# Attention value product as a 2x2 block product with seven multiplications in five of eight query blocks

## The edit

In blocks 2 to 6 the value product of a step is done as a 2x2 block product: the blocks are the two key tiles by the two halves of 256 queries, and the two halves of the 256 columns of the rows. Seven products of 128 columns (each three float16 matmuls, for two tiles of 128 queries) take the place of eight; their operands are sums of blocks. For the weights, ScalarE makes the high part on a fixed grid (it adds 5 into float16 and takes 5 off again), and VectorE forms three float16 sums and one in between. For the rows, four sums per pair of key tiles are made once, during block 1, and overwrite the residual rows in `xres`; the residual is read again from DRAM and the rows after attention are kept in DRAM until block 7. The epilogue adds the seven products up, h and its high part move from VectorE to ScalarE, and the pieces of the epilogue are spread over steps 2 to 15 in most blocks. The diagonal of ones is taken off the weights, no longer off the sum. The normalised rows are written in place.

```diff
-        ph = sb("ph", [P, 2, 2 * IB], F16)
-        pl = sb("pl", [P, 2, 2 * IB], F16)
-        accs = sb("accs", [P, TB, D + 1])
+        phl = sb("phl", [P, 2, 2, 2 * IB], F16)
+        accx = sb("accx", [P, AXT])
...
+        def vmix(h, u, i, part):
+
+            base = h * 4 * IB + u * 2 * IB + part * IB + i * P
+            return xr16[:, base:base + P] if isinstance(h, int) else xr16[:, bass.ds(base, P)]
...
+        T_ORDER = (1, 2, 0, 3, 4, 5, 6, 7)
+        T_STEP = tuple(NP + i for i in (0, 2, 8, 10, 12, 13, 15, 16))
+        T_FIRST = (None,) + tuple(NP + i for i in (0, 3, 8, 10, 12, 13, 15))
+        DENSE = (4, 5, 6, 8, 9, 10)
+        SPARSE = (4, 7, 9, 12, 13, 15)
+        H_AT = [DENSE if b in (0, NB - 2) else SPARSE for b in range(NB - 1)]
...
+            load_x_again(0)
+            for b in range(NB - 2):
+                sp.wait_ge(x1_kept, b + 2)
+                sp.dma_start(x1keep[b], xs.rearrange("p t d -> p (t d)")).then_inc(x1_out, 16)
+                sp.wait_ge(x1_out, 16 * (b + 1))
+                load_x_again(b + 1)
                 sp.wait_ge(epi_ok, b + 1)
                 h_transposes(b, ht_in)
...
+            def pv_mixed(b, h, u, start=False, stop=False):
+
+                pe.wait_ge(p_ok, b * NP + 2 * h + u + 1)
+                if start:
+                    pe.wait_ge(t_ok, 3)
+                else:
+                    pe.wait_ge(t_ok, h + 1)
+                j0, j1 = 2 * (2 * h + u), 2 * (2 * h + u) + 1
+                raw, mix = phl[:, u], smix[u]
+                for p in range(HP):
+                    if start:
+                        pe.wait_ge(acc_out, TB * (b - 1) + 2 * p + 2)
+                    side, main = acc[:, 2 * p, :], acc[:, 2 * p + 1, :]
+
+                    def product(a, at, v_hi, v_lo, dst, low_dst, fresh=False):
+
+                        a_hi, a_lo = (a[:, part, at * HB + p * P:at * HB + (p + 1) * P] for part in range(2))
+                        pe.matmul(dst, a_hi, v_hi, start=fresh, stop=False, skip_group_check=True)
+                        pe.matmul(low_dst, a_hi, v_lo, start=False, stop=False, skip_group_check=True)
+                        return pe.matmul(dst, a_lo, v_hi, start=False, stop=stop, skip_group_check=True)
+                    product(raw, 0, vtile(j0, -1, P + 1), vtile(j0, VLO, P), side[:, 0:P + 1], side[:, 1:P + 1], fresh=start)
+                    product(raw, 2, vtile(j1, -1, P + 1), vtile(j1, VLO, P), side[:, P + 1:2 * P + 2], side[:, P + 2:2 * P + 2])
+                    product(raw, 3, vmix(h, u, 3, 0), vmix(h, u, 3, 1), main[:, 2 * P:3 * P], main[:, 2 * P:3 * P], fresh=start)
+                    product(mix, 0, vmix(h, u, 2, 0), vmix(h, u, 2, 1), main[:, 3 * P:4 * P], main[:, 3 * P:4 * P])
+                    product(raw, 1, vmix(h, u, 0, 0), vmix(h, u, 0, 1), main[:, 0:P], main[:, 0:P])
+                    product(mix, 1, vmix(h, u, 1, 0), vmix(h, u, 1, 1), main[:, P:2 * P], main[:, P:2 * P])
+                    mm = product(mix, 2, vtile(j1, P, P + 1), vtile(j1, VLO + P, P), side[:, 2 * P + 2:CW], side[:, 2 * P + 2:CW - 1])
+                    if stop and p == 0:
+                        mm.then_inc(m_half, 1)
+                mm.then_inc(pv_ok, 1)
+
+            def attention_mixed(b):
+
+                for u in range(2):
+                    scores(b, 1, u)
+                    pv_mixed(b, 0, u, start=(u == 0))
+                with pe.Fori(1, NP // 2 - 1) as h:
+                    for u in range(2):
+                        scores(b, h + 1, u)
+                        pv_mixed(b, h, u)
+                for u in range(2):
+                    scores(b + 1, 0, u)
+                    pv_mixed(b, NP // 2 - 1, u, stop=(u == 1))
+
+            with pe.Fori(MB, NB - 1) as b:
+                attention_mixed(b)
...
+            def mix_high(i):
+
+                g = T_ORDER[i]
+                act.wait_ge(t_sum, i + 1)
+                act.wait_ge(vl_ok, g + 1)
+                act.activation(tgroup(g, 0), tsum.rearrange("p (i q c) -> p i q c", i=4, q=2), ACT.Copy).then_inc(t_hi, 1)
+
+            def grid_high(n, u):
+
+                act.wait_ge(exp_ok, n + 1)
+                act.wait_ge(pv_ok, n - 1)
+                act.activation(ph[:, u], ebuf[:, u], ACT.Identity, bias=five[:, 0:1]).then_inc(grid_ok, 1)
+                act.wait_ge(grid_ok, n - MB * NP + 1)
+                act.activation(ph[:, u], ph[:, u], ACT.Identity, bias=five[:, 1:2]).then_inc(shi_ok, 1)
+
+            def h_rows(b):
+
+                act.wait_ge(hbias_ok, b + 1)
+                for t in range(TB):
+                    ins = act.activation(rows(b)[:, t], xs[:, t], ACT.Identity, bias=hbias[:, t:t + 1], scale=rstd[:, 1, t:t + 1])
+                ins.then_inc(h_ok, 1)
+
+            def h_row_high(b):
+
+                act.wait_ge(h_ok, b + 1)
+                act.wait_ge(ht_in, b * HT + 1)
+                act.activation(hrow_hi.rearrange("p (t d) -> p t d", t=TB), rows(b), ACT.Copy).then_inc(hhi_ok, 1)
+
+            def drain_mixed(b):
+
+                act.wait_ge(epi_ok, b)
+                for p in range(HP):
+                    if p == 0:
+                        act.wait_ge(m_half, b - MB + 1)
+                    else:
+                        act.wait_ge(pv_ok, NP * (b + 1))
+                    act.activation(accx[:, 4 * HP * P + p * CW:4 * HP * P + (p + 1) * CW], acc[:, 2 * p, 0:CW], ACT.Copy).then_inc(acc_out, 1)
+                    act.activation(accx[:, p * 4 * P:(p + 1) * 4 * P], acc[:, 2 * p + 1, :], ACT.Copy).then_inc(acc_out, 1)
+
+            act.wait_ge(five_ok, 2)
+
+            def step(n):
+
+                b, jp = n // NP, n % NP
+                if n in T_STEP:
+                    mix_high(T_STEP.index(n))
+                softexp(n, n % 2)
+                if jp == 1 and b >= 2:
+                    (drain if b - 1 < MB else drain_mixed)(b - 1)
+                if MB <= b < NB - 1:
+                    grid_high(n, n % 2)
+                if b >= 1 and jp == H_AT[b - 1][3]:
+                    h_rows(b - 1)
+                    h_row_high(b - 1)
+            for n in range(NP - 1, NP + 2):
+                step(n)
             act.wait_ge(xt_lo, KD * NB)
             drain(0)
...
+            for n in range(NP + 2, NB * NP):
...
+            def drop_own(u, half):
+
+                tiles = bass.AP(phl, u * 4 * IB + half * 2 * P, [[8 * IB, P], [IB + P, 2], [1, P]])
+                return ve.tensor_tensor(tiles, tiles, bass.AP(ident, 0, [[P, P], [0, 2], [1, P]]), ALU.subtract)
...
+            def split_mixed(n, u, own=None):
+
+                slot = [phl[:, u, :, i * HB:(i + 1) * HB] for i in range(4)]
+                out = [smix[u][:, :, i * HB:(i + 1) * HB] for i in range(3)]
+                ve.wait_ge(shi_ok, n - MB * NP + 1)
+                ve.wait_ge(pv_ok, n - 1)
+                low = mixing(ve.tensor_tensor(pl[:, u], ebuf[:, u], ph[:, u], ALU.subtract))
+                ve.wait_ge(mixed, low)
+                if own is not None:
+                    ve.wait_ge(mixed, mixing(drop_own(u, own)))
+                ve.wait_ge(mixed, mixing(ve.tensor_tensor(out[0], slot[0], slot[1], ALU.subtract)))
+                s1 = mixing(ve.tensor_tensor(slot[1], slot[1], slot[3], ALU.add))
+                ve.wait_ge(mixed, s1)
+                s2 = mixing(ve.tensor_tensor(out[1], slot[1], slot[0], ALU.subtract))
+                ve.wait_ge(mixed, s2)
+                ve.tensor_tensor(out[2], slot[2], out[1], ALU.subtract).then_inc(p_ok, 1)
...
+            def add_up(b, first):
+
+                if first:
+                    ve.wait_ge(acc_out, TB * (b + 1))
+                    u2 = counted(ve.tensor_tensor(mslot(1), mside(1), mslot(1), ALU.add))
+                    ve.wait_ge(ec, u2)
+                    u3 = counted(ve.tensor_tensor(mslot(3), mslot(1), mslot(3), ALU.add))
+                    ve.wait_ge(ec, u3)
+                    u4 = counted(ve.tensor_tensor(mslot(1), mslot(1), mslot(0), ALU.add))
+                    ve.wait_ge(ec, u4)
+                    return
+                counted(ve.tensor_tensor(mslot(2), mslot(3), mslot(2), ALU.subtract))
+                c12 = counted(ve.tensor_tensor(mslot(1), mslot(1), mside(2 * P + 2), ALU.add))
+                ve.wait_ge(ec, c12 - 1)
+                c22 = counted(ve.tensor_tensor(mslot(3), mslot(3), mslot(0), ALU.add))
+                ve.wait_ge(ec, c22)
+                c11 = counted(ve.tensor_tensor(mslot(0), mside(1), mside(P + 2), ALU.add))
+                ve.wait_ge(ec, c11)
...
+            def epi_h_bias(b):
 
                 ve.wait_ge(rstd_ok, NB + 2 * b + 2)
-                for t in range(TB):
-                    ve.tensor_scalar(accs[:, t, 0:D], xtile(b)(t),
-                                     mv[:, 1, t, 0:1], rstd[:, 1, t:t + 1], ALU.subtract, ALU.mult).then_inc(ec, 1)
+                ve.scalar_tensor_tensor(out=hbias[:, :], in0=mv[:, 1, :, 0], scalar=-1.0, in1=rstd[:, 1, :],
```

(173 more changed lines are left out.)

209 lines of the change are left out of this document (96 added, 113 removed).

## The computation

```python
def attn(x, W, b):                                   # x: (1, 4096, 256)
    x_tran = jnp.matmul(x, W) + b
    weights = jnp.einsum('bsd,btd->bst', x_tran, x)
    lw = _loc_weights(4096)                          # 1 / |i - j|, 0 on the diagonal
    weights = jnp.exp(jnp.tanh(weights * lw))
    weights = weights * (1.0 - jnp.eye(4096))
    weights = weights / (jnp.sum(weights, axis=-1, keepdims=True) + EPS)
    return jnp.matmul(weights, x)

x = x + _layernorm(attn(_layernorm(x), W, b))
x = x + _layernorm(moe_ffn(_layernorm(x), ...))      # top 2 of 8 experts by the mean row, F = 1024
```

## Where the time went without the edit

| | value |
|---|---|
| median of 3 runs | 1052.32 us (1052.08 to 1053.17) |
| profiled execution | 1052.41 us, span 1050.2 us |
| PE busy | 1035.8 us (99%) |
| PEld busy | 702.7 us (67%) |
| DVE busy | 838.2 us (80%) |
| ACT busy | 522.1 us (50%) |
| POOL busy | 120.3 us (11%) |
| granted TensorE clock | 0.996 of full speed |

### Its profile

How to read it: one execution, slowest core, us unless ns; L and a number is a source line. 1 busy time by engine, 2 the same in 40 slices (tenths; PEclk the granted TensorE clock), 3 DMA queues, 4 the chain that set the end, 5 groups by cost and what they waited for, 6 DMA issues and landing times.

```text
span 1050.2 us, 22008 instructions
## 1 busy us (share of the span) xinstructions
PE 1035.8 (99%) x8129; PEld 702.7 (67%) x8129; DVE 838.2 (80%) x1314; ACT 522.1 (50%) x641; POOL 120.3 (11%) x116
## 2 busy tenths in 40 slices
PE   8999999999999999999999999999999999999998
PEld 5666666666666666666666666666667777776765
DVE  8999588578579669768758857878998898898876
ACT  5566444444443444444444444445467677677642
POOL 2223001001002002000100100105700000000000
PEclk9999999999999999999999999998999999999999
DMA  8000000000000000000000000036300000000001
GB/s 315 17 0 0 1 1 18 3 0 7 13 0 0 20 0 0 20 0 0 20 0 0 15 5 1 8 101 214 60 1 21 0 20 20 0 20 20 0 21 41
DMA packets 36747, 26.33 MB, mean 25 GB/s; under 512 B 20016, under 2 KB 36208, under 8 KB 36336
## 3 DMA queue, kind: packets, MB, share of 16 engines
q1 hardware_dynamic: 35824, 25.67, 8.3%
q10 hardware_dynamic: 896, 0.30, 0.1%
HBM read 17.54 MB, written 4.23 MB: 21 GB/s over the span
## 4 chain that ended last, share of the span: by engine, by line
PE 86%; DVE 7%; issue 3%; SPq 2%; DMA 1%; ACT 0%; POOL 0%; DVEq 0%; ACTq 0%
PE sc L558 28%; PE sc L756 14%; PE acc L570 9%; PE acc L572 9%; PE acc L574 9%; PE acc L827 4%; PE acc L829 4%; PE acc L828 4%; PE sc L547 2%; DVE htot L1229 1%; SPq L365 1%; DVE zbuf L1157 1%; DVE ph L1174 1%; DVE pl L1176 1%; PE acc L774 1%
## 5 line engine op out<-in xcount | busy, mean ns | idle before, releaser
L886 ACT ACTIVATE zbuf<-zbuf 128x1024 f32<-128x1024 f32 x128 | 135.3, 1057 | 336.3 <-DVE zbuf L1157 336.1
L1157 DVE TENSOR_TENSOR zbuf<-sc,lw 128x1024 f32<-128x1024 f32 x128 | 156.6, 1224 | 146.7 <-PE sc L558 144.7
L570 PE MATMUL acc<-vmat,ph 128*128 (+1 forms) x968 | 263.8, 272 | 2.3 <-DVE pl L1176 2.3
L572 PE MATMUL acc<-vmat,ph 128*128 (+1 forms) x968 | 264.7, 273 | 0.0
L574 PE MATMUL acc<-vmat,pl 128*128 (+1 forms) x968 | 263.0, 272 | 0.0
L1176 DVE TENSOR_TENSOR pl<-ebuf,ph 128x1024 f16<-128x1024 f32 x123 | 168.9, 1373 | 4.3
L558 PE MATMUL sc<-xtTh,xnTh 128*128 (+1 forms) x508 | 151.0, 379 | 1.1 <-DVE xnTl L1283 1.1
L558 PE MATMUL sc<-xtTl,xnTh 128*128 (+1 forms) x508 | 151.1, 379 | 0.0
L558 PE MATMUL sc<-xtTh,xnTl 128*128 (+1 forms) x508 | 151.1, 379 | 0.0
L756 PE MATMUL sc<-xtTh,vmat 128*128 (+1 forms) x512 | 141.9, 380 | 0.0
L891 ACT ACTIVATE ebuf<-zbuf 128x1024 f32<-128x1024 f32 x128 | 135.3, 1057 | 9.6
(11 more groups left out here) (250 smaller groups left out, 1652.8 us busy)
## 6 DMA issues: line engine op xcount, KB each, us to landing
xres<-in_L_attn_x_dram SPq DMA_DIRECT2D x7, 512.0 KB, 7.1
lw<-in_L_ffn_w_dram SPq DMA_DIRECT2D x14, 256.0 KB, 4.6
out_dram<-xres SPq DMA_DIRECT2D x7, 512.0 KB, 2.9
xnTh<-in_L_ffn_w_dram SPq DMA_DIRECT2D x8, 256.0 KB, 4.3
xnTl<-in_L_ffn_w_dram SPq DMA_DIRECT2D x8, 256.0 KB, 5.6
lw<-lflat SPq DMA_DIRECT2D x1, 1792.0 KB, 14.3
lw<-lflat SPq DMA_DIRECT2D x1, 1232.0 KB, 10.1
xn_f<-in_L_ffn_b_dram SPq DMA_DIRECT2D x1, 1024.0 KB, 4.9
```

Source lines behind the costliest of these rows:

```text
L570: pe.matmul(acc[:, t, 0:D + 1], ph[:, u, s * IB + t * P:s * IB + (t + 1) * P], vtile(jt, 0, D + 1), start=(start and s == 0), stop=False)
L572: pe.matmul(acc[:, t, 0:D], ph[:, u, s * IB + t * P:s * IB + (t + 1) * P], vtile(jt, VLO, D), start=False, stop=False)
L886: act.activation(zbuf[:, u], zbuf[:, u], ACT.Tanh).then_inc(tanh_ok, 1)
L1157: ve.tensor_tensor(zbuf[:, u].rearrange("p (s c) -> p s c", s=2), sc[:, u], lwpair(b, jp), ALU.mult).then_inc(z_ok, 1)
```

## On the chip

The kernel now needs 2.4% more time.

The changed kernel takes 1078.28 us (median of four executions, 1078.17 to 1078.36) against 1052.32 us: 26 us slower, ratio 1.0245 with a 95% interval of 1.0227 to 1.0263.

The account below looks back on a forecast made before the run. VectorE's lumps stalling ScalarE were to bound blocks: 16 x 4.35 + 5.3 + about 10 = 85.5 us, +17 us over five blocks, +1 us in block 1. From 1052.32 us, likeliest 1069 us, range 1034 to 1090.

Parts of the forecast that it names:

- TensorE was the limit before, and 42 narrow matmuls are faster than 24 wide ones: Value product of a step: TensorE limits before; if it stayed the limit, 80 steps would give back 28 us.
- 4.78 us: TensorE's time per changed step, read from feed-forward products of the same shape: 23 steps fill 110 us.
- The base: Block time before the change: 39 steps in 200 us, 5.13 us a step or 82.1 us a block.
- The once-a-block pieces of VectorE: VectorE's work done once a block: about 13 us, in lumps of 1 to 2.5 us, with no room left.
- ScalarE behind VectorE as the series that sets the block: In changed blocks, weighing waits behind each VectorE lump and ScalarE behind weighing; lumps stall ScalarE by length less 0.4 us.
- The sum of that series: A changed block: 16 x 4.35 + 5.3 + about 10 = 85.5 us.
- the 17 us of five blocks: Loss forecast for five blocks of 85.5 us each: +17 us.
- A float16 sum of 512 columns at 0.35 us: VectorE's four new sums per step: 0.35 us each, from float32's 0.69 us and the cast's half time per element.
- the rival with sums at 0.69 us: VectorE's float16 sums run at the float32 rate: 6.1 us a step, kernel about 1130 us, chance 0.08.
- The row mixes in block 1 and the residual through DRAM: Block 1: eight row mixes, some 24 us of VectorE into about 25 us of slack, +1 us; the residual's reload hides.
- The strongest way to the other side: Buffers two steps deep soak up VectorE's lumps, TensorE stays the limit: about 1028 us; faster overall had chance 0.27.

## Afterwards

### Why the prediction was right in its direction, short in its size and wrong in its mechanism

The main cause of the measured loss is VectorE. The change gives it four float16 sums per step, 0.46 us apart, 1.84 us in each of 80 steps. With those four sums left out, and all the rest of the change in place, the kernel took 1029.67 us (one execution); with them it took 1078.28 us. That is 48.6 us for the sums against the 22.5 us that the seven products save on TensorE, and the difference is the 26 us that the kernel lost.

How the sums cost more than they take from a free engine: a step of VectorE without epilogue work is now about 4.1 us, under TensorE's 4.95 us. But its weighing needs scores that TensorE makes only one product ahead, so VectorE cannot get far ahead. In an ordinary step it waits for the scores and its weights are ready a little early; these two together are the room for a piece of the epilogue. They were 2.15 and 1.75 us, 3.9 us in all, in the kernel before, and are 0.76 and 0.56 us, 1.3 us in all, in the changed one. A step with a piece of 2.2 us now lasts 6.3 us, and TensorE runs dry (it waited 0.47 to 0.76 us for the weights of the next step, and lost some 0.6 us more by its slow start). In the next steps VectorE waits for TensorE's scores and the loss is not won back. In the kernel before, a step of 7.46 us made TensorE wait 0.4 us. Laying the same work on more steps, in smaller pieces, gave 16.3 us back (1061.98 us) at the same busy time of VectorE, which shows that this unevenness is a large part.

Two things on other engines add to it. With TensorE's loops written out the kernel took 1066.95 us, 11.3 us less, and with ScalarE's second pass left out 1070.86 us, 7.4 us less. With both it took 1059.92 us, still 33 us above the 1026.85 us of the kernel with one pass and no sums.

Point by point:

- **TensorE was the limit before, and 42 narrow matmuls are faster than 24 wide ones.** Right. The forecast was 28 us to gain; it is 22.5 us with the sums left out. Scores and product together take 4.95 us a step, where the forecast had counted 4.78 us. The base was mis-sized too: a block took 84.3 us, and the forecast had 82.1, as it counted the steps that began in a window of 200 us. The time between two marks of the same kind, here the drains, would have shown it.
- **The once-a-block pieces of VectorE have no room left and are what costs.** Right in kind, and confirmed by the run with smaller pieces.
- **ScalarE behind VectorE as the series that sets the block** (each piece stalls ScalarE by its length less 0.4 us, and ScalarE's 4.35 us sets the other steps; 85.5 us a block). This is the step that failed. With one of ScalarE's passes left out, the kernel gained 7.4 us where this series would have given some 33. In a block of 90 us ScalarE waited 13.5 us for VectorE's weighing, and VectorE 2.2 us for ScalarE. The other steps go by TensorE's 4.95 us, and the ones with a piece by VectorE's own 6.3 us; ScalarE matters little more than where the drain stands between its passes. Its four passes took 4.41 us where they stood back to back, so their size was nearly right.
- **The sum of that series.** Its three terms, 16 steps of 4.35 us, 5.3 us and about 10 us, make 84.9 us, not 85.5; that alone would turn the 17 us of five blocks into 14. And the 17 us were counted from the base of 82.1 us a block. From the true base of 84.3 us, a block of 85.5 us would have cost 6 us in all. Blocks 2 to 6 measured 87.0 to 90.3 us each.
- **A float16 sum of 512 columns at 0.35 us.** Too low: 0.425 us each and 0.46 us from one to the next, since each waits for the last; that is 0.44 us a step for the four. The row of a float32 sum of 256 columns, 0.425 us, was the right one. A float32 sum of 512 columns takes 0.69 us, so half the columns save 0.26 us and some 0.16 us stay, and a float16 sum of 512 columns takes as long as a float32 one of 256. The Trainium skill, VectorE: DVE Perf Modes (What auto-detection actually checks), says that a two-source operation on 16-bit tensors alone goes at double rate; the trace agrees, 0.425 us against 0.69 us for 512 float32 columns. So the rival with sums at 0.69 us, and 1130 us, fell. (Its 6.1 us a step do not follow from its terms: 1.2, 1.25 and four times 0.69 us make 5.2 us, or 6.0 with the pieces of 13 us spread over 16 steps.)
- **Not foreseen: TensorE starts slowly when the weights come late.** In the loop, the first 21 matmuls of a product have register instructions between them and took about 1.8 us instead of 1.2 in the eight steps of a block in which the weights were ready 0.24 us or less before TensorE was, or after it. With the loops written out no product was slow, and the kernel took 11.3 us less. This is a loss on top of VectorE's, and it makes each late arrival cost more.
- **The row mixes in block 1 and the residual through DRAM.** Right: block 1 took 0.2 us more, where 1 us was forecast, and with the sums left out the DRAM traffic was all there and TensorE was busy for the whole block.
- **The strongest way to the other side, that two buffers soak up the pieces (1028 us).** It did not come; it is, to 2 us, the time of the kernel without the sums. With the pieces in it, each step that had one took 6.0 to 8.0 us.

That 1069 us was near 1078 us is luck in good part. The low sum and the missing slow starts made the forecast too low; the stalls of ScalarE, counted too high, and the base of a block, counted 2.2 us too short, made the forecast loss larger.

### What to carry to other kernels

Before giving an engine more work per step, read how much room it has in an ordinary step: its wait for the engine that sets the pace, and how early its result is ready. Set the largest piece that it does once in a while against these two together (3.9 us here before, 1.3 us after), not the mean of its work against the mean step. A piece that is longer stalls the engine that sets the pace, and is to be cut smaller first. Take the cost of a float16 operation at double rate from the float32 row with half the columns (0.425 us here), fixed part and all. Measure a period from one recurring instruction to the next, not by counting what falls in a window.

### What the runs showed of the hardware that was not expected

- TensorE's loop with computed addresses ran at full pace where the weights were ready 1.06 us or more before TensorE was, and at 0.26 us for three matmuls of 128 columns instead of 0.17 where that was 0.24 us or less, or where it had to wait. Nine of 16 steps of the shown block were hit in whole or part; with constant addresses none was, though TensorE waited up to 1.37 us for weights there.
- A float16 sum of VectorE that met a GpSimd pass took 2.00 us instead of 0.43 (the pass ran for 2.10 us), once a block. The Trainium skill, SBUF — State Buffer (Who interferes with whom), says that a VectorE instruction with two SBUF inputs contends with a GpSimd instruction that reads SBUF, and that the later one is held until the first is done. The trace agrees with both: the sum ended 0.28 us after the pass. This is not new: in the kernel before, a VectorE instruction of 1.23 us took 2.80 us beside such a pass, 1.57 us more, just as the sum does. No run took the pass away, so what it costs the kernel is not measured.
- ScalarE's pass of 1024 columns took 1.148 us with a bias from SBUF and, in the run with one pass, 1.057 us as a plain copy. The Trainium skill, ScalarE: Activation LUTs (What ACT_TABLE_LOAD costs), gives about 93 ns for such an operand; the trace agrees, as the two differ by 91 ns.
